# A four-layer graph network on one core: turned edge features stored in runs of 2 KB, and the third layer's path product over 128 rows

## The edit

In DRAM the rows of a group in `m.ef_t` and `m.sh_t` are ordered by feature and then chunk, where they were ordered by chunk and then feature; a feature's four chunks of 128 edges lie together, as they do in SBUF. Layer 1 loads the two groups of a pair in two transfers, so that the rows land in the partitions as before. In layer 3 the 64 loaded rows come in the new order, and the constant `m.pick_sh` is built for that order. The tile `sh_t` and `m.pick_sh` have 128 partitions, where they had 64; the upper 64 rows of `sh_t` are set to zero once, and the path product runs over all 128.

```diff
-    m.pick_sh = sb("pick_sh", [K * NS, K, NPATH])
+    m.pick_sh = sb("pick_sh", [P, K, NPATH])
...
-                v.tensor_scalar(sh_place[:, j:j + 1], place[:, :], -float(j * NS), None, ALU.add)
+                v.tensor_scalar(sh_place[:, j:j + 1], place[:, :], -float(j), None, ALU.add)
             v.tensor_copy(ki_f[:, :], ki[:, :])
-            v.tensor_copy(kj_f[:, :], kj[:, :])
+            v.tensor_scalar(kj_f[:, :], kj[:, :], float(K), None, ALU.mult)
...
-                v.scalar_tensor_tensor(m.pick_sh[:, j, :], kj_f[:, :], sh_place[0:K * NS, j:j + 1], coeff[:, :],
+                v.scalar_tensor_tensor(m.pick_sh[:, j, :], kj_f[:, :], sh_place[:, j:j + 1], coeff[:, :],
                                        ALU.is_equal, ALU.mult)
...
                 for to, n, of in ((m.ef_t, NEF, feat_t[C_EF:C_EF + NEF, s, :, :]), (m.sh_t, NS, feat_t[C_SH:C_SH + NS, s, :, :])):
-                    sp.dma_start(to.rearrange("(q g c) e -> q c g e", g=G, c=n)[bass.ds(q, 1), :, :, :]
+                    sp.dma_start(to.rearrange("(q c g) e -> q c g e", g=G, c=n)[bass.ds(q, 1), :, :, :]
                                  .rearrange("q c g e -> (q c) g e"), of).then_inc(kept.sems[s], 16)
...
-        row_in.use(SLOTS, 1)
+        row_in.use(SLOTS, 2)
...
-                sp.dma_start(ef_t[:, s, :, :], m.ef_t.rearrange("(g c) e -> c g e", c=P)[:, bass.ds(u * 2, 2), :]
-                             ).then_inc(row_in.sems[s], 16)
+                for n in range(2):
+                    sp.dma_start(ef_t[:, s, n, :], m.ef_t.rearrange("(q c g) e -> g c q e", c=NEF, g=G)[:, :, bass.ds(u * 2 + n, 1), :]
+                                 .rearrange("g c q e -> g c (q e)")).then_inc(row_in.sems[s], 16)
...
-        sh_t = sb(f"d_sh_t_{layer}", [K * NS, DEEP, P])
+        sh_t = sb(f"d_sh_t_{layer}", [P, DEEP, P])
...
-                    sp.dma_start(sh_t[:, k, :], m.sh_t.rearrange("(g c) e -> c g e", c=K * NS)[:, bass.ds(q, 1), :]
+                    sp.dma_start(sh_t[0:K * NS, k, :], m.sh_t.rearrange("(g c) e -> c g e", c=K * NS)[:, bass.ds(q, 1), :]
                                  .rearrange("c g e -> c (g e)")).then_inc(row_in.sems[k], 16)
...
             if weighted:
+                v.memset(sh_t[K * NS:P, :, :], 0.0)
                 v.memset(value[:, :, G:, :], 0.0).then_inc(padded, 1)
```

More of the change, by code:

```diff
@@ L275, in load_constants @@
         ki = ctx.enter_context(nc.sbuf_tensor("ki", [F, NPATH], I32))
-        kj = ctx.enter_context(nc.sbuf_tensor("kj", [K * NS, NPATH], I32))
+        kj = ctx.enter_context(nc.sbuf_tensor("kj", [P, NPATH], I32))
         ko = ctx.enter_context(nc.sbuf_tensor("ko", [NPATH, 1], I32))
         ki_f = ctx.enter_context(nc.sbuf_tensor("ki_f", [F, NPATH], F32))
-        kj_f = ctx.enter_context(nc.sbuf_tensor("kj_f", [K * NS, NPATH], F32))
+        kj_f = ctx.enter_context(nc.sbuf_tensor("kj_f", [P, NPATH], F32))
         ko_f = ctx.enter_context(nc.sbuf_tensor("ko_f", [NPATH, 1], F32))
@@ L283, in load_constants @@
         sh_place = ctx.enter_context(nc.sbuf_tensor("sh_place", [P, K], F32))
-        coeff = ctx.enter_context(nc.sbuf_tensor("coeff", [K * NS, NPATH], F32))
+        coeff = ctx.enter_context(nc.sbuf_tensor("coeff", [P, NPATH], F32))
         b_f2 = ctx.enter_context(nc.sbuf_tensor("b_f2", [P, F], F32))
@@ L301, in load_constants @@
             (m.w2[:, :], w["w2"]), (m.b2[:, :], rows(w["b2"], P)),
-            (ki[:, :], rows(w["ki"], F)), (kj[:, :], rows(w["kj"], K * NS)),
-            (ko[:, :], w["ko"].rearrange("(n a) -> n a", a=1)), (coeff[:, :], rows(w["coeff"], K * NS)),
+            (ki[:, :], rows(w["ki"], F)), (kj[:, :], rows(w["kj"], P)),
+            (ko[:, :], w["ko"].rearrange("(n a) -> n a", a=1)), (coeff[:, :], rows(w["coeff"], P)),
         ]
```

## What the kernel has to compute

```python
def _L1_gnn_ref(h, edge_index, edge_features, n, W1, b1, W2, b2):
    rows, cols = (edge_index[0], edge_index[1])
    msg_input = jnp.concatenate([h[rows], h[cols], edge_features], axis=-1)
    hidden = jax.nn.gelu(msg_input @ W1 + b1, approximate=False)
    messages = hidden @ W2 + b2
    return jax.ops.segment_sum(messages, rows, num_segments=n)

def _L3_gnn_ref(x, sh, coeff, src, dst, ki, kj, ko):      # 64 paths
    xg = x[src]
    vals = coeff[None, :] * xg[:, ki] * sh[:, kj]
    msg = jnp.zeros((sh.shape[0], D_OUT), dtype=x.dtype).at[:, ko].add(vals)
    return jnp.zeros((x.shape[0], D_OUT), dtype=x.dtype).at[dst].add(msg)
...
x = x + _L0_gnn_ref(h, edge_attr_20, edge_weight, src, dst, ...)   # h: relu of the layer norm of x, each time
x = x + _L1_gnn_ref(h, edge_index, edge_attr_32, 12500, ...)
x = x + _L2_gnn_ref(h, src, dst)
x = x + _L3_gnn_ref(h, edge_attr_16, coeff, src, dst, ki, kj, ko)
```

## Where the time went without the edit

| | us |
|---|---|
| time, median of 3 runs | 10731.4 (10729.41 to 10734.33) |
| profiled execution, its own time | 10773.28 |
| span of the profiled execution | 10771.5 |
| TensorE (PE) busy | 9736.8 (90%) |
| VectorE (DVE) busy | 7150.4 (66%) |
| ScalarE (ACT) busy | 4613.9 (43%) |
| GpSimd (POOL) busy | 4048.2 (38%) |
| mean granted TensorE clock | 0.897 of 2.4 GHz |

### One profiled run, no edit

How to read it: one execution, slowest core, us unless ns; L and a number is a source line. 1 busy time by engine, 2 the same in 40 slices (tenths; PEclk the granted TensorE clock), 3 DMA queues, 4 the chain that set the end, 5 groups by cost and what they waited for, 6 DMA issues and landing times. The chain is left out here.

```text
span 10771.5 us, 295622 instructions
## 1 busy us (share of the span) xinstructions
PE 9736.8 (90%) x73830; PEld 8438.2 (78%) x73831; DVE 7150.4 (66%) x20458; ACT 4613.9 (43%) x11021; POOL 4048.2 (38%) x3959
## 2 busy tenths in 40 slices
PE   5399999999788888989998999798886999999999
PEld 4298888888677778968888999688775997777776
DVE  9577777777687888995557999666555663333333
ACT  0076666767566661042225666433554222222222
POOL 0077777777444441007770000000774003333332
PEclk9999999999899999999999999799999995555555
DMA  9966666666699998837886666488776662111122
GB/s 401 391 220 228 225 224 227 229 228 227 206 351 347 352 349 268 276 99 268 281 276 189 184 184 167 148 288 279 208 207 114 195 205 67 52 52 52 52 52 59
DMA packets 1688006, 2268.63 MB, mean 211 GB/s; under 512 B 400299, under 2 KB 1156947, under 8 KB 1675155
## 3 DMA queue, kind: packets, MB, share of 16 engines
q1 hardware_dynamic: 1444498, 1592.13, 45.9%
q0 software_dynamic: 243456, 675.91, 19.2%
HBM read 1014.07 MB, written 1253.25 MB: 210 GB/s over the span
## 5 line engine op out<-in xcount | busy, mean ns | idle before, releaser
L834 POOL DMA_INDIRECT edges_by_dst<-x_nodes,o_index x1664 | 1746.9, 1050 | 561.3 <-issue 393.5
L1951 ACT ACTIVATE d_onehot<-d_onehot_bf 128x512 f32<-128x512 bf16 x1136 | 756.8, 666 | 1797.2 <-PE d_sum_ps L1975 1410.1
L1897 POOL DMA_INDIRECT node_table<-h_by_src,d_index x568 | 544.1, 958 | 2018.0 <-DVE d_index L1908 1838.1
L1975 PEld LDWEIGHTS d_sum_ps<-d_onehot,d_value 128*128 128x128 f32 x4544 | 1010.6, 327 | 368.6 <-issue 364.7
L1897 POOL DMA_INDIRECT node_table<-g_by_src,d_index x568 | 568.4, 1001 | 1799.3 <-DVE d_value L1925 1176.1
L1159 DVE TENSOR_TENSOR segment_sums<-segment_sums,d_sum_ps 128x128 f32 (+1 forms) x1136 | 323.1, 284 | 1361.6 <-PE d_sum_ps L1975 1014.8
L1975 PE MATMUL d_sum_ps<-d_onehot,d_value 128*128 128x128 f32 x4544 | 1177.6, 441 | 0.0
L1582 POOL DMA_INDIRECT hidden_by_src<-segment_sums,c_index x568 | 588.2, 1036 | 970.4 <-DVE segment_sums L1530 782.8
L745 PE MATMUL o_look_ps<-node_table,o_onehot_t 98*128 98x196 f32 x3328 | 786.7, 361 | 31.5 <-DVE segment_sums L635 26.0
L1285 PE MATMUL a_own_ps<-node_table,segment_sums 128*128 x4544 | 649.6, 286 | 181.4 <-ACT segment_sums L1312 124.7
L1324 POOL DMA_INDIRECT messages_by_src<-segment_sums,a_index x568 | 559.9, 986 | 635.3 <-DVE segment_sums L1256 422.7
(11 more groups left out here) (227 smaller groups left out, 22656.4 us busy)
## 6 DMA issues: line engine op xcount, KB each, us to landing
a_rows_in<-edges_by_dst SPq DMA_DIRECT2D x568, 360.0 KB
edges_by_dst<-node_table SPq DMA_DIRECT2D x99, 2048.0 KB, 47.4
b_rows_in<-messages_by_src SPq DMA_DIRECT2D x568, 258.0 KB
messages_by_src<-node_table SPq DMA_DIRECT2D x416, 352.0 KB
e_hidden<-hidden_by_src SPq DMA_DIRECT2D x568, 256.0 KB
h_by_src<-f_out SPq DMA_DIRECT2D x568, 256.0 KB
hidden_by_src<-node_table SPq DMA_DIRECT2D x416, 349.5 KB
f_places<-sloc_rows SPq DMA_DIRECT2D x284, 256.0 KB, 3.9
```

What stands on the lines that cost most here:

```text
L834: pool.indirect_dma_start(m.by_a, bass.IndirectOffsetOnAxis(ap=index[:, k, j:j + 1], axis=0), rows[:, k, j, 0:SENT], None).then_inc(sent.s ...
L1897: pool.indirect_dma_start(other[:, k, :, :].rearrange("p g c -> p (g c)"), None, source, bass.IndirectOffsetOnAxis(ap=index[:, k, :], axis ...
L1951: act.activation(oh[:, k % 2, :, :], oh_bf[:, k % 2, :, :].rearrange("p n g -> p g n"), ACT.Copy).then_inc(widened.sem, 1)
L1975: last = pe.matmul(sum_ps[k % SLOTS][:, 0:P], value[:, b, j:j + F // columns, :].rearrange("p g f -> p (g f)"), oh[:, b, j, :], start=j == ...
```

## Timing with the edit

The edit saved 9.0% of the run time.

| | before | after |
|---|---|---|
| time, median | 10730.4 us (4 runs) | 9763.1 us (4 runs, 9754.81 to 9764.78) |
| ratio, with its 95% interval | | 0.9097 (0.9081 to 0.9112) |
| span of the profiled execution | 10771.5 us | 9760.1 us |
| mean granted TensorE clock | 0.897 | 0.978 |

The account below looks back on a forecast made before the run. The prediction took layer 0's messages as held by DMA and layer 3's sums by PE at half clock. Savings of 90 us and 810 us add up to 900 us, giving 9830 us, range 9690 to 9990.

Parts of the forecast that it names:

- The 64 rows of the path product hold the clock at half, and 128 rows let it rise: Layer 3's sums: 64-row path keeps the clock at 0.50; 128 rows, half zeros, let it rise, 3.155 to about 1.72 us a group.
- Layer 3's gain: Layer 3's sums, 568 groups: 1.43 us less per group at the risen clock, or 810 us in all.
- The store in runs of 2 KB: Layer 0's messages, held by DMA: 48 runs of 2 KB replace 192 of 512 bytes, 0.16 us a group, 90 us.
- there PE bounds, and I count nothing: Layer 1's feature load: keeps 512-byte pieces, becomes two transfers per pair; PE bounds there, so no change in time counted.
- The slower case of the prediction: Clock stays, store brings nothing, split load holds layer 1's 284 pairs by 0.2 us each: 10790 us; slower by over 0.2%: 0.02.
- If the clock stays at half, about 10640 us: Layer 3's clock does not rise, so only the store's part is left: about 10640 us in total.

## Review

### Why the prediction was right, and which of its terms were not

The prediction named the cause and the direction: the clock of TensorE in the last stage. It forecast 9830 us; 9763.1 us were measured. One step of it missed, and two sizes were off.

- **The 64 rows of the path product hold the clock at half, and 128 rows let it rise: right, and shown.** This is the main cause of the measured 967 us. In the kernel before, layer 3's sums ran at a granted clock of 0.50 (1.2 GHz) with PE busy 250 of every 250 us; in the changed kernel they run at 1.00, and the stage takes 798.8 us instead of 1790.8 us. With nothing but the 128-row path put into the kernel before, the whole took 9752.3 us, ratio 0.9081; with nothing but the 64 rows put back into the changed kernel it took 10768.2 us, at a clock of 0.50. With the 64-row path made twice, so that PE had more passes, the clock stayed at 0.50 and the stage grew to 2274.8 us. So it isn't lack of PE work that kept the clock down. The 64 rows that were added hold zeros, and do it all the same. The output behind the sums, 196 passes over 64 rows that the change leaves alone, bears this out: behind an idle gap of 1.8 us the clock of the changed kernel falls from 1.00 back to 0.50 there, and from 9700 to 9735 us PE is busy 35 of 35 us and the clock stays at 0.50.

  The Trainium skill, on the page "TensorE: Matmul & The Clock Gate", section "What's actually happening", says that "the default state is throttled, and activity releases the throttle". The traces here agree: the changed kernel enters layer 3's sums at 0.50, after an idle PE, and is at 1.00 from 8900 us on. They also show that PE can be busy all the time and stay at half: in the kernel before, at 250 of 250 us busy, it stayed at 0.50 for the stage's 1790 us.

- **Layer 3's gain, forecast as 810 us: mis-sized, 992 us measured.** The forecast took 1.72 us a group at full clock: 1.16 us for the eight passes plus 0.6 to 0.7 us for the path, less the small overlap that the half-clock trace showed. At full clock the passes take 1.05 us and the path 0.60 us by the trace, but path follows path after 1.33 us, since each starts while the other ends. The stage's mean is 1.41 us a group (798.8 us over 568). The forecast also put VectorE and GpSimd at about 1.25 us a group each; by the busy times of the kernel before it was 1.1 and 1.0 us (87.59 and 79.14 us in 250, at 3.155 us a group). Neither was the limit, so this changed nothing in the sum.

- **The store in runs of 2 KB, forecast as 90 us: mis-sized, 51 us measured.** Layer 0's messages went from 1184.9 to 1133.9 us, that is 0.09 us a group and not 0.16. The store is what did it: with the old store and the path over 128 rows the stage took 1190.4 us, and with the new store and the path over 64 rows 1135.2 us. The DMA share of the stage is 1.02 before and 1.01 after, at 347 and 364 GB/s. The bytes are the same; only the cost of the pieces went, and it was small. The Trainium skill, on the page "DMA: Bandwidth & Descriptors", section "Specifications", gives 512 bytes or more as the least transfer for line rate. The trace is in line with that: going from 512 bytes to 2 KB for these stores raised the stage's rate by only 5% (347 to 364 GB/s).

- **Layer 1's load of the features, "there PE bounds, and I count nothing": wrong, 88 us lost.** PE bounded that loop only before the change. Layer 1's terms went from 797.4 to 885.1 us. From 4900 to 5600 us the queue of SP, which issues the loads, waited 208.9 us for PE before the change, and the trace lists no wait of it after. With the rows in the new order the issue of one transfer takes 569 ns on SP's queue, and the load behind it, of the edges' places, which the change leaves alone, about 1.0 us instead of 0.33 us; two feature loads and one load of places come to about 2.4 us (1.34 and 1.07) of the 3.12 us that a pair takes in the mean, and PE gets through 2569 passes in 250 us where it got through 2858. With the load split in two but the rows in the old order the stage took 799.9 us and an issue 333 ns, so it is the new order, with the address pattern that reads it, and not the number of transfers; which of the two stays open. The slower case of the prediction put this cost down to the split and priced it at 0.2 us a pair, 57 us; it was the order, and it measured 0.31 us (88 us over 284 pairs).

- **"If the clock stays at half, about 10640 us": wrong by the same step.** With the 64-row path put back into the changed kernel it took 10768.2 us, 0.27% more than before the change (0.16 to 0.38%). So the new order of rows, with its store in runs of 2 KB, costs time by itself: the 51 us gained in layer 0 were more than paid back in layer 1.

The sum came within 67 us in part by luck, as errors cancelled: layer 3 gave 182 us more than forecast, and the other two stages 127 us less (39 and 88). What was no luck is that nearly all of the gain was forecast from the one term, layer 3's clock, that brought it.

### What to carry to other kernels

Look at the granted clock of each stage before costing its matmuls: a stage at 0.50 with PE fully busy may have time to give back. Here a product over half of the rows held the clock; padding its rows with zeros cost no passes and took off more than half of the stage's time. When a layout is changed for the writer, price the reader's transfers too, in the issue time on the queue that reads, not in bytes or number of transfers alone. And a full-clock estimate should be made from the distance between starts, not from a sum of busy times.

### What the runs showed that was not expected

- PE that is busy without a gap can stay at half clock for a whole stage: 250 of 250 us busy at 0.50, also with the path's passes doubled. Layer 1's loop, half of whose passes are over 32 rows, ran at 1.00, so a narrow pass alone doesn't decide. Those passes are short, though: in a pair, 16 of them take 0.73 us and the 16 over 128 rows 2.05 us. How many narrow passes a loop can hold was not tried.
- The stage behind the sums, the output, is such a stage too, in both kernels: 196 passes over 64 rows, about 40 us of a busy PE at 0.50. The change left it as it was; what 128 rows would bring there was not tried.
- Two feature transfers for each pair of groups, both of 512-byte pieces, were run with either order of rows. With the pieces 2 KB apart in DRAM and the partitions in another order, an issue took 569 ns instead of 333 ns, and the next transfer on the queue, unchanged, took about three times as long to issue (medians 1102 and 333 ns).
